# A residual block in Winograd form on one core: steady steps of three engines reordered, and 7 waits per image on TensorE instead of 18

### Which function is being tuned?

```python
# x: (32, 64, 56, 56) float32; w1, w2: (64, 64, 3, 3)
def _conv3x3(x, w):
    return jax.lax.conv_general_dilated(x, w, window_strides=(1, 1), padding=((1, 1), (1, 1)),
                                        dimension_numbers=('NCHW', 'OIHW', 'NCHW'))
def _bn(x, gamma, beta, mean, var):
    inv = gamma * jax.lax.rsqrt(var + 1e-05)
    return x * inv[None, :, None, None] + (beta - mean * inv)[None, :, None, None]
out = jax.nn.relu(_bn(_conv3x3(x, w1), g1, b1, m1, v1))
out = _bn(_conv3x3(out, w2), g2, b2, m2, v2)
return jax.nn.relu(out + x)
```

### What does the change do?

On TensorE, the second part of a steady step was `inner_products_2(s-1, half)`, then `outer_products(1, s, half)`, for each half; now the outer products of conv 1 come first. The waits on `xlo_ready` and, in most places, `hlo_ready` and one of two on `joined` are dropped, since another wait of the same engine implies them. VectorE and ScalarE do the same operations per image in another order: the second `relu_hidden` of an image moves from the next step into its own, the high and low parts of conv 1's outer input move from the step before into their own step. The first two steps and the last ones are reordered too. The number of matmuls, vector and scalar operations and transfers stays.

```diff
@@ TensorE
-                    pe.wait_ge(hlo_ready["t1"], n + more)
+                elif half == 0 or more:
                     pe.wait_ge(hlo_ready["t2"], n + more)
                 pe.wait_ge(res_ready, 2 * n + half + 1)
...
-            def outer_products(conv, n, b, half):
-                pe.wait_ge(joined[conv], 2 * n + half + 1)
+            def outer_products(conv, n, b, half, joined_since=False):
+                if not joined_since:
+                    pe.wait_ge(joined[conv], 2 * n + half + 1)
...
                 for half in range(2):
                     if now:
-                        pe.wait_ge(xlo_ready["inner"], s)
-                        wait(pe, joined[2], 2 * (s - 2) + half + 1)
+                        pe.wait_ge(joined[2], 2 * (s - 2) + half + 1)
                         for i, bank in ((2, SUM_T2), (1, SUM_T1)):
                             sum_products(1, half, i, bank, passes_of(1, i, k % 2), False).then_inc(inner[1], 1)
                     if store:
-                        pe.wait_ge(hlo_ready["outer"], s if is_step(s, N + 1) else s - 1)
-                        outer_products(2, s - 2, k % 2, half)
+                        if not now:
+                            pe.wait_ge(hlo_ready["outer"], s if is_step(s, N + 1) else s - 1)
+                        outer_products(2, s - 2, k % 2, half, now)
                 for half in range(2):
+                    if now:
+                        outer_products(1, s, k % 2, half)
                     if last:
                         inner_products_2(s - 1, half)
-                    if now:
-                        pe.wait_ge(xlo_ready["outer"], s - 1)
-                        outer_products(1, s, k % 2, half)
@@ VectorE, steady step
+                if ahead:
+                    difference_x(s + 1, ka)
                 if last:
                     sum_hidden(s - 1)
+                    difference_hidden(s - 1)
                 if there_is(s, s - 2):
                     join(2, s - 2, 1, before_conv2(s - 2))
                 if last:
-                    difference_hidden(s - 1)
+                    outer_hidden(s - 1)
+                if now:
+                    split_x("outer", s, k)
+                    join(1, s, 0, (2, s - 2))
                 if last:
                     split_hidden("t1", s - 1, kl % 2)
-                if now:
-                    join(1, s, 0, (2, s - 2))
-                if last:
                     split_hidden("t2", s - 1, kl % 2)
-                if last:
-                    outer_hidden(s - 1)
-                if ahead:
-                    difference_x(s + 1, ka)
+                    split_hidden("outer", s - 1, kl % 2)
                 if now:
                     join(1, s, 1, (2, s - 2))
-
                 if ahead:
                     outer_x(s + 1, ka)
-                if last:
-                    split_hidden("outer", s - 1, kl % 2)
-                if ahead:
                     split_x("inner", s + 1, ka)
-
                 if last:
                     join(2, s - 1, 0, before_conv2(s - 1))
-                if ahead:
-                    split_x("outer", s + 1, ka)
@@ ScalarE, steady step
+                if now:
+                    high_x("outer", s, k)
                 if last:
-                    relu_hidden(s - 1, 1)
+                    high_hidden("t1", s - 1, kl % 2)
                 if now:
                     copy_sum(1, s, 0)
                 if last:
-                    high_hidden("t1", s - 1, kl % 2)
+                    high_hidden("t2", s - 1, kl % 2)
                 if there_is(s, s - 2):
                     relu_out(s - 2, 0)
                 if last:
-                    high_hidden("t2", s - 1, kl % 2)
-                if last:
+                    high_hidden("outer", s - 1, kl % 2)
                     residual(s - 1, kl, 0)
                 if now:
                     copy_sum(1, s, 1)
                 if there_is(s, s - 2):
                     relu_out(s - 2, 1)
-                if last:
-                    high_hidden("outer", s - 1, kl % 2)
-                    copy_sum(2, s - 1, 0)
-                    residual(s - 1, kl, 1)
                 if ahead:
                     high_x("inner", s + 1, ka)
                 if now:
                     relu_hidden(s, 0)
-                if ahead:
-                    high_x("outer", s + 1, ka)
+                if last:
+                    residual(s - 1, kl, 1)
+                    copy_sum(2, s - 1, 0)
+                if now:
+                    relu_hidden(s, 1)
                 if last:
                     copy_sum(2, s - 1, 1)
@@ VectorE, steps 0 and 1 (the last steps and those of ScalarE are reordered in the same manner)
                     join(1, 0, 0, (2, -2))
+                    low_weights(dve, 1)
                     difference_x(1, 1)
                     join(1, 0, 1, (2, -2))
-                    low_weights(dve, 1)
+                    outer_x(1, 1)
                     split_x("inner", 1, 1)
-                    outer_x(1, 1)
                     scale_filters_2()
-                    return
-                if is_step(s, 1):
-
-                    outer_hidden(0)
-                    join(1, 1, 0, (2, -1))
                     dve.wait_ge(w2_scaled, 1)
                     double_inner_filters(dve, 2, chain(dve, prep[2]))
-                    join(1, 1, 1, (2, -1))
+                    return
+                if is_step(s, 1):
+
                     sum_hidden(0)
+                    join(1, 1, 0, (2, -1))
+                    outer_hidden(0)
                     difference_hidden(0)
                     difference_x(2, 2)
+                    low_weights(dve, 2)
+                    join(1, 1, 1, (2, -1))
```

More of the change, by code:

```diff
@@ L411, in sum_hidden @@
                 dve.wait_ge(hidden_ready, 2 * n + (2 if half is None else half + 1))
-                wait(dve, inner[2], 4 * n)
+                if not isinstance(n, int) or n < 2:
+                    wait(dve, inner[2], 4 * n)
                 nc.vector.tensor_tensor(t_inner[:, 0, rows], hid_data[:, 0, rows, 0:WQ], hid_data[:, 1, rows, 0:WQ],
@@ L428, in outer_hidden @@
                     dve.wait_ge(hidden_ready, 2)
+                if is_step(n, N - 1):
+                    dve.wait_ge(hidden_ready, 2 * n + half + 1)
                 wait(dve, hlo_ready["outer"], n)
@@ L447, in step @@
                     outer_hidden(N - 1, 0)
+                    join(2, N - 2, 1, before_conv2(N - 2))
+                    outer_hidden(N - 1, 1)
+                    sum_hidden(N - 1, 1)
+                    difference_hidden(N - 1, 1)
                     split_hidden("t1", N - 1, kl % 2, 0)
                     split_hidden("t2", N - 1, kl % 2, 0)
-                    sum_hidden(N - 1, 1)
-                    difference_hidden(N - 1, 1)
-                    join(2, N - 2, 1, before_conv2(N - 2))
                     split_hidden("outer", N - 1, kl % 2, 0)
-                    outer_hidden(N - 1, 1)
                     split_hidden("t1", N - 1, kl % 2, 1)
                     split_hidden("t2", N - 1, kl % 2, 1)
+                    split_hidden("outer", N - 1, kl % 2, 1)
                     join(2, N - 1, 0, before_conv2(N - 1))
-                    split_hidden("outer", N - 1, kl % 2, 1)
                     return
@@ L463, in step @@
                     join(1, 0, 0, (2, -2))
+                    low_weights(dve, 1)
                     difference_x(1, 1)
                     join(1, 0, 1, (2, -2))
-                    low_weights(dve, 1)
+                    outer_x(1, 1)
                     split_x("inner", 1, 1)
-                    outer_x(1, 1)
                     scale_filters_2()
+                    dve.wait_ge(w2_scaled, 1)
+                    double_inner_filters(dve, 2, chain(dve, prep[2]))
                     return
                 if is_step(s, 1):
+                    sum_hidden(0)
+                    join(1, 1, 0, (2, -1))
                     outer_hidden(0)
-                    join(1, 1, 0, (2, -1))
-                    dve.wait_ge(w2_scaled, 1)
-                    double_inner_filters(dve, 2, chain(dve, prep[2]))
-                    join(1, 1, 1, (2, -1))
-                    sum_hidden(0)
                     difference_hidden(0)
                     difference_x(2, 2)
+                    low_weights(dve, 2)
+                    join(1, 1, 1, (2, -1))
                     split_hidden("outer", 0, 0)
-                    outer_x(2, 2)
                     split_x("inner", 2, 2)
                     join(2, 0, 0, before_conv2(0))
-                    low_weights(dve, 2)
-                    split_x("outer", 2, 2)
+                    outer_x(2, 2)
                     return
+                if ahead:
+                    difference_x(s + 1, ka)
                 if last:
                     sum_hidden(s - 1)
+                    difference_hidden(s - 1)
                 if there_is(s, s - 2):
@@ L623, in step @@
```

(27 more changed lines are left out.)

### What does the profiler show before the change?

The page is one execution under the profiler, slowest core; times in us unless marked ns, Lnnn a source line. Parts: engine busy times, 40 slices in busy tenths (PEclk is TensorE's granted clock), DMA queues, the critical chain, the costliest instruction groups (busy, mean ns, idle before and its releaser), DMA issues.

```text
span 572.9 us, 8992 instructions
## 1 busy us (share of the span) xinstructions
PE 566.1 (99%) x3050; PEld 541.5 (95%) x3050; DVE 543.3 (95%) x465; ACT 493.2 (86%) x744; POOL 30.4 (5%) x41
## 2 busy tenths in 40 slices
PE   8999999999999999999999999999999999999997
PEld 4679999999999999999999999999999999999997
DVE  6999999999999999999999999999999999999985
ACT  4689888899888889888899888998888998888895
POOL 3000000000000000000000000000000000000000
PEclk9999999999999999999999999999999999999999
DMA  8735444545435554445554445554355554351013
GB/s 296 191 100 171 144 108 152 145 144 166 148 91 148 165 144 154 125 122 144 158 159 139 119 142 144 144 171 145 92 153 156 144 161 140 103 146 56 29 56 113
DMA packets 31407, 79.20 MB, mean 138 GB/s; under 512 B 2592, under 2 KB 19104, under 8 KB 31392
## 3 DMA queue, kind: packets, MB, share of 16 engines
q1 hardware_dynamic: 26784, 66.05, 31.7%
q0 software_dynamic: 4464, 12.89, 14.7%
q10 hardware_dynamic: 144, 0.07, 0.1%
HBM read 53.31 MB, written 25.69 MB: 138 GB/s over the span
## 4 chain that ended last, share of the span: by engine, by line
PE 95%; DMA 2%; DVE 1%; issue 1%; ACT 0%; SPq 0%; DVEq 0%
PE psum L708 95%; DMA x_inner<-x_dram 2%; DVE psum L404 0%; DVE x_outer L382 0%; DVE x_lo L390 0%; ACT x_hi L538 0%; DVE w_lo L198 0%; DVE out_sb L345 0%; ACT out_sb L608 0%; SPq L247 0%; SPq L269 0%; DVE t_outer L430 0%; DVEq L144 0%
## 5 line engine op out<-in xcount | busy, mean ns | idle before, releaser
L708 PE MATMUL psum<-x_hi,w_hi 128*128 128x420 f32 x488 | 168.8, 346 | 1.4 <-DVE w_lo L198 1.4
L708 PE MATMUL psum<-x_hi,w_lo 128*128 128x420 f32 x488 | 166.1, 340 | 0.0
L708 PE MATMUL psum<-x_lo,w_hi 128*128 128x420 f32 x488 | 165.8, 340 | 0.0
L404 DVE TENSOR_TENSOR psum<-psum,z 128x784 f32<-128x784 f32 (+1 forms) x128 | 126.8, 991 | 3.7 <-ACT hidden L578 1.6
L708 PEld LDWEIGHTS psum<-x_hi,w_hi 128*128 128x128 f32 x488 | 91.5, 188 | 7.5 <-issue 5.0
L708 PEld LDWEIGHTS psum<-x_lo,w_hi 128*128 128x128 f32 x488 | 91.7, 188 | 0.5
L708 PEld LDWEIGHTS psum<-x_hi,w_lo 128*128 128x128 f32 x488 | 91.7, 188 | 0.4
L708 PE MATMUL psum<-h_hi,w_hi 128*128 128x392 f32 x256 | 87.2, 341 | 0.0
L708 PE MATMUL psum<-h_lo,w_hi 128*128 128x392 f32 x256 | 87.2, 341 | 0.0
L708 PE MATMUL psum<-h_hi,w_lo 128*128 128x392 f32 x256 | 87.2, 340 | 0.0
L578 ACT ACTIVATE hidden<-psum,bias,half_inv 64x56 f32<-64x56 f32 (+2 forms) x128 | 84.6, 687 | 2.5 <-PE psum L708 1.2
(11 more groups left out here) (66 smaller groups left out, 805.7 us busy)
## 6 DMA issues: line engine op xcount, KB each, us to landing
x_sb<-x_dram SPq DMA_DIRECT2D x32, 814.0 KB, 4.8
out_dram<-out_sb SPq DMA_DIRECT2D x63, 392.0 KB, 2.8
x_inner<-x_dram SPq DMA_DIRECT2D x31, 406.0 KB, 3.2
x_inner<-x_dram POOLq DMA_DIRECT2D x31, 406.0 KB, 5.1
out_dram<-out_sb SPq DMA_DIRECT2D x2, 196.0 KB, 2.3
z<-w_dram SPq DMA_DIRECT2D x1, 384.0 KB, 3.6
out_sb<-w_dram SPq DMA_DIRECT2D x1, 384.0 KB, 6.3
bn<-params_dram ACTq DMA_DIRECT2D x1, 68.0 KB, 3.8
```

Source lines behind the costliest of these rows:

```text
L404: nc.vector.tensor_tensor(psum[:, half, EVEN:ODD + 1, 0:width], t1, z[:, half, :, 0:width], ALU.add).then_inc(joined[conv], 1)
L708: ins = nc.tensor.matmul(sums, w[:, i, far, :], t[:, j0:j1, 0:WQ], start=not onto and at == 0, stop=at == len(todo) - 1, skip_group_check= ...
```

### How fast was the old version?

| | before |
|---|---|
| time, median of 3 | 574.03 us |
| the profiled execution, its own time | 574.53 us |
| its span | 572.9 us |
| TensorE matmul busy | 566.1 us (99%), 3050 matmuls |
| TensorE weight load busy | 541.5 us (95%) |
| weight loads' idle time charged to "issue", all kernel | 13.5 us in 54 gaps |
| VectorE busy | 543.3 us (95%) |
| ScalarE busy | 493.2 us (86%) |
| granted TensorE clock | 1.00 |
| DMA, share of 16 engines' span, both data queues | 31.7% and 14.7% |
| chain that ended last | TensorE 95%, DMA 2%, VectorE 1% |

### Did it help?

The edit saved 1.4% of the run time.

| | before | after |
|---|---|---|
| time, median | 574.13 us (4 runs, 573.83 to 574.92) | 566.00 us (4 runs, 565.72 to 566.24) |
| ratio, 95% interval | | 0.9857 (0.9842 to 0.9872) |
| span of the profiled execution | 572.9 us | 564.2 us |
| TensorE matmul / weight load busy | 99% / 95% | 99% / 96% |
| VectorE / ScalarE busy | 543.3 / 493.2 us | 542.3 / 486.7 us |

What follows compares the result with a forecast made beforehand. TensorE was taken to bound the steady state, not quite at its own pace. Steady stalls 7.5 us and the start 0.7 us were summed to -8 us: 566.0 us, between 562.8 and 571.5.

Steps and rivals of the forecast that it cites:

- the reason given for the larger part: Steady steps: every residual gets one group of 12 matmuls more (2.1 us), so about two stalls per image go, 7.5 us.
- TensorE bounds the kernel but not at its own pace; at most 0.34 us per image can be had.: Steady state: 17.36 us per image against 17.02 without stalls; at most 0.34 us per image, 10 us over 30 images.
- About two stalls per image go, 0.25 us x 30 = 7.5 us.: Steady steps on TensorE: stalls before the residual's products and from VectorE's lateness go, 0.25 us per image over 30 images.
- The inner products of conv 2 wait for the residual; one group more ahead of it removes the stall.: TensorE, steady step: 0.13 us lost at the late residual; 12 matmuls more (2.1 us) ahead of each residual.
- VectorE idles for the late second `relu_hidden`, and its lateness reaches the joins.: VectorE, steady steps: idles 13.0 us in all; the lateness reaches the joins and so the residual; the relu follows earlier.
- Some of the 11 dropped waits may give a little more.: TensorE, steady steps: 11 dropped waits may add a little gain, no size given; the loop's turns may keep some.
- The start gives 0.7 us.: First steps: the low weights of conv 2 come before a join, worth up to 1.4 us, counted as 0.7.
- The new order fits, with about 2 us of slack before each join.: Steady steps: the new order fits in 17.1 us per image with about 2 us of slack before each join.

### Why the prediction came true in total and missed in its steps

566.0 us were forecast and 566.00 us measured, faster by 8.1 us (ratio 0.9857, 0.9842 to 0.9872). That the total agreed this closely is partly luck: the steady steps and the end gave 7.05 us where 7.5 were forecast, the start 1.65 where 0.7 were forecast, and the reason given for the larger part didn't hold.

**The main cause of the gain.** In the old order TensorE lost about 0.26 us per image to chains of waits through ScalarE and VectorE that take a little longer than its own work: one over two images of 34.7 us (VectorE 15.2, TensorE 8.9, ScalarE 10.4, hand-overs 0.2), where TensorE alone needs 34.2, and inside a step one of 4.1 us against 4.0. When both were loosened by small moves in the old order, a third of 8.3 us against 8.2 took over. The new orders of the three engines together leave room in all of them: the residual of the second half ends 1.7 us and the join before a step 0.9 us ahead of the matmuls that need them, the weight loads are busy 99.8% of the time instead of 97.7%, and an image takes 17.10 us instead of 17.36. The smaller number of waits has no measurable part in it: with the 11 dropped waits put back the kernel took 565.75 us. Between the two profiled executions, 8.7 us apart, the 28 steps from 3 to 30 gave 6.90 us, the start 1.65 and the end 0.15.

Point by point:

- *"TensorE bounds the kernel but not at its own pace; at most 0.34 us per image can be had."* Right in kind. 0.26 us per image came, to a pace of 0.1781 us per matmul; the 0.1773 taken from one group of equal matmuls was a little low, as the kernel after, with no late start to be seen in three steps, doesn't reach it. The late starts of the kernel before account for nearly all of the 0.26 us: between 296 and 349 us they are 0.13 us on average at the step's start and 0.10 behind the late residual.
- *"About two stalls per image go, 0.25 us x 30 = 7.5 us."* The size was right: 0.25 us in each of the 28 steps from 3 to 30, 6.90 us.
- *"The inner products of conv 2 wait for the residual; one group more ahead of it removes the stall."* This is the step that failed. In the new kernel the stall is gone (the residual ends 1.7 us early), but it was a symptom, and one group more is not what brings the gain. With the second residual put one place earlier in ScalarE's order the stall went and the kernel took 577.3 us instead of 574.3. With only TensorE's order changed, so that each residual had its one group more, it took 603.2 us: `copy_sum` then waits 1.01 us for its products, which come a group later, and hands this on. And with everything of the change but TensorE's steady order, it took 752.3 us.
- *"VectorE idles for the late second `relu_hidden`, and its lateness reaches the joins."* Right, and it was one of the limits: with `difference_x` moved into that idle time, the wait fell from 13.0 to 0.9 us and the stall at the step's start went. But the time fell only to 572.7 us, as the chain inside the step, 4.09 us against 4.0, then held TensorE; with the second residual moved earlier as well it was 572.9 us. The prediction took each stall for a loss that goes by itself; what TensorE loses is set by the longest chain, and with that one gone by the next.
- *"Some of the 11 dropped waits may give a little more."* They give nothing that can be measured: with all 18 waits back in the new order the kernel took 565.75 us.
- *"The start gives 0.7 us."* It was mis-sized: 1.65 us at the first matmul of step 3 (53.19 against 51.54 us). By step 2 it was 2.05 us: TensorE's waits of 1.37 us for the low weights and 0.78 us for a join are gone, against a new one of 0.74 us for the low part of the second image, and where the rest comes from stays open. In step 2 late starts gave 0.4 us back.
- *"The new order fits, with about 2 us of slack before each join."* It fits, but with half of that slack: the join ahead of a step ends 0.9 us early, the other three joins of the step before it 1.0 to 1.4 us. VectorE is busy for 197.5 of 200 us, so it idles 1.2%, some 0.2 us per image; that more work than this on it would stall TensorE again is an estimate from that row, not tried.

What stays open: which moves of the new order could be left out. The pairs of orders were tested as wholes, and with the old sequence on TensorE no other order was tried beyond the two moves (the second residual earlier, `difference_x` first). The reordered first and last steps were not tried by themselves either.

### What carries over to other kernels?

Where three engines are nearly full in a software pipeline (here 99, 95 and 86% busy), write down the chains of waits that close on themselves, with the time of each link, and compare each with the work that the bounding engine has over the same steps; a stall names only the chain that is longest just now. An order that one engine changes by itself moves the release of the others' in-order work: here each half of the change cost 5% and 31%, and both together gained 1.4%. Waits that are fulfilled long before are a poor target: 11 fewer per image gained nothing measurable here.

### What did the hardware show that was not expected?

- A late weight load cost less than its own idle time, in two places: where the residual was late in the kernel before, the loads idled 0.19 us, the matmul came 0.04 us late and the one behind it 0.08 us. The load then stood 0.03 us ahead of its matmul (309.36 and 309.39), where the undisturbed one before it stood 0.19 us ahead (308.98 and 309.17). The Trainium skill states ("TensorE: Matmul & The Clock Gate", section "Architectural detail: the array is 16× 32×32, not 1× 128×128") that TensorE can take weight loads ahead of matmuls in flight; the trace agrees with these 0.19 us.
- Putting the 11 fulfilled waits per image back on an engine that is busy all the time cost nothing to be seen beside the spread of the runs (565.75 against 566.00 us).
- With everything of the change but TensorE's steady order, TensorE stood still twice a step, for 2.2 and 1.7 us, and behind some of these waits its granted clock fell from 2.4 to 1.2 GHz (0.50 from 308.2 to 311.1). It did so behind two of five waits in 52 us, one of each length, and the mean over the run was 0.94. With only TensorE's order changed it stood still once a step, 1.0 us at most, and the clock stayed at 1.00.
